# Two weight loads issued by ScalarE on its own queue instead of by SyncE

## The chip, the cores and the metric

The kernel runs on the 8 cores of one Trainium2 chip. Each core gets one sequence of the batch and its own copy of the weights, and no core talks to another. The time is device microseconds of the slowest core.

## The reference, cut to what matters

A macaron block over x of 8 x 1024 x 128: half a feed-forward layer with ternary weights, a mixer layer (short convolution, long convolution, gated feed-forward), and the same half feed-forward layer again. The change touches the weights of the feed-forward layer, W1 and W2:

```python
def _ternary(w):
    scale = jnp.maximum(jnp.mean(jnp.abs(w)), 1e-08)
    return jnp.clip(jnp.round(w / scale), -1.0, 1.0)

def ffn(x, W1, b1, W2, b2):              # W1 512x128, W2 128x512
    h = jnp.einsum('bsd,fd->bsf', x, _ternary(W1)) + b1
    h = jax.nn.gelu(h, approximate=False)
    return jnp.einsum('bsf,df->bsd', h, _ternary(W2)) + b2

x = x + 0.5 * ffn(layernorm(x), W1, b1, W2, b2)
x = x + mixer(layernorm(x), ...)         # short conv, FFT conv, gate, gelu MLP
x = x + 0.5 * ffn(layernorm(x), W1, b1, W2, b2)
```

The scale of a weight matrix is the mean of its absolute values, so no ternary weight exists before the whole matrix has been loaded.

## The kernel before, in words

A core holds its 1024 tokens as 8 tiles of 128 tokens in `xres` and works on 4 blocks of two tiles. The order on every engine is written out by hand, with semaphores between the engines.

SyncE (the block headed `block.sync`) issues all loads at the start on one queue, in this order: the first half of x (`xres[:, 0:half]`, called x0 here), w1 (`w1s`), w2 (`w2s`), the small constants (`sm`, which hold the biases and pole arguments), the second half of x, then `mixw`, `lp_rows`, `res_rows` and `mlpw`. Each load raises a semaphore of its own when the whole of it has landed.

What waits for these loads:

- VectorE waits at `x_loaded[0]` for x0, then does the layer norm statistics of two blocks (`stats`, L774 to L788), normalises block 0 (`ffn_norm`, L797), makes the thresholds for w1 (`weights_below`, L841 to L847) and the ternary w1 (`ternary`, L852).
- ScalarE loads its table for the activations (L610), fills half of `t_mat` with zeros (L612), waits for w1 and sums its absolute values (L616), and then the same for w2.
- TensorE keeps itself busy with products of ones (`keep_warm`, L444), waits for the sum of w1 (L450), then turns block 0 (L324), waits for the sum of w2 (L455), does 7 more products of ones, and only then the first layer of block 0 (`ffn_up`, L345 and L346).
- GpSimd waits for `sm` and does `q_all` (L1179), and behind it the inverse root of block 1 (L1132).

The first result that all of these flow into is the residual of block 0: `ffn_residual(0)`, the first instance of L829 on VectorE. What follows there goes on engine by engine without another wait for one of these loads.

Of the kernel before, what the change touches and what calls it, by code (L numbers as in the profile page):

```python
# [56 lines left out]
def macaron_core(nc, x, w1t, w2t, smalls, pole_rows, residue_rows, mix_w, mlp_w, out):  # L57
    with ExitStack() as ctx:
        def sb(name, shape, dt=F32):
            return ctx.enter_context(nc.sbuf_tensor(name, shape, dt))  # L60
# [11 lines left out]
        sm = sb("small_in", [P, SMALL_COLS])  # L72
        w1s, w2s, below = sb("w1_raw", [P, FF]), sb("w2_raw", [P, FF]), sb("below", [P, 2, FF])
# [191 lines left out]
        def out_pieces(i):  # L265
            tiles = span(i)
            return (tiles,) if i < NB - 1 else tuple(slice(t, t + 1) for t in range(tiles.start, tiles.stop))
# [6 lines left out]
        @block.sync  # L274
        def _(sp):
            half = TILES // 2
            sp.dma_start(xres[:, 0:half, :], x[:, 0:half, :]).then_inc(x_loaded[0], 16)
            for dst, src, loaded in ((w1s[:], w1t, w1_loaded), (w2s[:], w2t, w2_loaded), (sm[:], smalls, small_loaded)):
                sp.dma_start(dst, src).then_inc(loaded, 16)
            sp.dma_start(xres[:, half:TILES, :], x[:, half:TILES, :]).then_inc(x_loaded[1], 16)  # L280
            for dst, src, loaded in ((mixw[:], mix_w, mix_loaded), (lp_rows[:], pole_rows, poles_loaded),
                                     (res_rows[:], residue_rows, residues_loaded), (mlpw[:], mlp_w, mlp_loaded)):
                sp.dma_start(dst, src).then_inc(loaded, 16)


            sp.wait_ge(v_zeroed, 1)
            sp.wait_ge(v_ready, 1)
            for q in range(QUADS):
                rq = slice(q * C, (q + 1) * C)
                sp.dma_start(v_mat[rq, :, q * S:(q + 1) * S], v_all[rq]).then_inc(v_placed, 16)  # L290
            sp.wait_ge(impulse_ready, 1)
            sp.dma_start(impulse_dram[:, :], impulse[:]).then_inc(impulse_stored, 16)
            sp.wait_ge(q_zeroed, 1)
            sp.wait_ge(q_ready, 1)

            def place_q(h, quads):
                for q in quads:
                    rq = slice(h * HALF + q * S, h * HALF + (q + 1) * S)
                    sp.dma_start(q_mat[rq, :, q * C:(q + 1) * C], q_pairs[rq]).then_inc(q_placed, 16)  # L299

            place_q(0, range(QUADS // 2))

            sp.wait_ge(t_zeroed, 2)
            sp.wait_ge(impulse_stored, 16)
            for q in range(QUADS):
                rq = slice(q * C, (q + 1) * C)
                src = bass.AP(impulse_dram, q * C * HW, [[1, C], [HW, C], [1, C]])
                sp.dma_start(t_mat[rq, :, rq], src).then_inc(t_placed, 16)  # L308
            place_q(0, range(QUADS // 2, QUADS))
            place_q(1, range(QUADS))  # L310

            for i in range(NB):

                for tiles in out_pieces(i):
                    sp.wait_ge(resid_done, NB + i + 1 + tiles.start % T4)
                    sp.dma_start(out[:, tiles, :], xres[:, tiles, :]).then_inc(out_stored, 16)
            sp.wait_ge(out_stored, 16 * PIECES)
# [288 lines left out]

        @block.scalar
        def _(act):
            act.wait_ge(consts, 1)
            act.activation(warm[:, 0:1], ones_f[:, 0:1], ACT.Gelu)  # L610

# [702 lines left out]
```

## Time and profile before

| what | value |
|---|---|
| time, median of 3 runs | 90.78 us |
| the 3 runs | 89.03, 90.99, 90.78 us |
| profiled execution, slowest cores (0 and 5) | span 89.3 us |
| profiled execution, all cores | spans 85.1 to 89.3 us |
| busy share of the span, slowest core | PE 83%, DVE 78%, POOL 54%, ACT 52% |
| DMA, slowest core | 4.67 MB, mean 52 GB/s |

The profiled execution is one more execution than the three timed ones; its own time is known as the span of its slowest core, 89.3 us, between the lowest and the middle of the three. Times in the rows are microseconds from the start of the span of the core that they come from. The eight cores run the same program, so that where their rows differ, it is the loads and the clock that differed.

### The profile page before, as it was taken

To read this page: it belongs to the slowest core of one execution; us is meant where nothing else is said; L and a number is where in the kernel's file an instruction comes from. 1 tells how busy PE (TensorE), PEld (TensorE's weight loads), DVE (VectorE), ACT (ScalarE), POOL (GpSimd) and SP (SyncE) were. 2 spreads that over 40 slices of the span, in tenths; PEclk is the share of its full clock that TensorE was granted. 3 is DMA by queue.
4 is the path that set the end of the run, shared out by engine and by line. 5 is a ranking of instruction groups with operands and counts; after the bars stand their busy time and mean duration, and the time that the engine had idled before them with its cause. 6 is when DMAs were issued, how large, how long until landed. Compare 5 with 4: busy or idle time off the path is not lost.

```text
span 89.3 us, 2118 instructions; the slowest of 8 cores (85.1 to 89.3 us)
## 1 busy us (share of the span) xinstructions
PE 73.9 (83%) x776; PEld 62.0 (69%) x776; DVE 69.6 (78%) x207; ACT 46.5 (52%) x118; POOL 48.5 (54%) x69
## 2 busy tenths in 40 slices
PE   4923999786998792699969797998998999998970
PEld 2601767474997781598958775997997999686950
DVE  4519987989999999978159557688799888997770
ACT  6706126926899693448427001235823479866800
POOL 6403887748898389489991002077143113974900
PEclk9999555999999999999985985569999999999999
DMA  0949970000000045014672000000000000001103
GB/s 1 185 157 340 329 290 11 0 0 4 0 7 0 0 50 71 21 18 76 107 118 42 0 7 0 4 0 0 0 0 7 4 0 0 0 0 65 60 1 117
DMA packets 12666, 4.67 MB, mean 52 GB/s; under 512 B 10864, under 2 KB 11632, under 8 KB 12656
## 3 DMA queue, kind: packets, MB, share of 16 engines
q1 hardware_dynamic: 12656, 4.54, 21.2%
q8 instruction: 6, 0.10, 0.5%
q14 instruction: 4, 0.03, 0.1%
HBM read 3.46 MB, written 0.56 MB: 45 GB/s over the span
## 4 chain that ended last, share of the span: by engine, by line
DVE 36%; PE 27%; DMA 13%; SPq 7%; issue 6%; POOL 4%; ACT 3%; DVEq 0%
DMA xres<-x 6%; DVE xn L797 5%; DVE h_lo L823 5%; DVE bn L774 4%; SPq L299 4%; DMA q_mat<-q_pairs 3%; SPq L308 3%; PE bank L528 3%; PE bank L564 3%; PE bank L324 3%; DMA impulse_dram<-impulse 3%; PE banks L516 3%; DVE mv L780 2%; PE bank L444 2%; DVE impulse L879 2%
## 5 line engine op out<-in xcount | busy, mean ns | idle before, releaser
L1132 POOL TENSOR_TENSOR rstd<-var,mhalf 128x2 f32<-128x2 f32 x12 | 9.1, 756 | 16.7 <-DVE var L788 14.0
L444 PE MATMUL bank<-ones_h 128*128 128x256 f16 x47 | 10.7, 392 | 1.3 <-DVE ones_h L914 1.3
L1132 POOL TENSOR_TENSOR r_z<-z_ss,mhalf 128x2 f32<-128x2 f32 x4 | 2.9, 714 | 13.1 <-DVE sq L1024 7.9
L632 ACT ACTIVATE h<-banks,small_in 128x256 f32<-128x256 f32 x18 | 7.4, 483 | 2.8 <-PE banks L346 2.8
L375 PE MATMUL bank<-w_wide,h 128*128 128x128 f32 x48 | 8.8, 292 | 0.0
L444 PEld LDWEIGHTS bank<-ones_h 128*128 128x128 f16 x47 | 6.2, 141 | 3.3 <-DVE ones_h L914 1.3
L774 DVE BATCH_NORM_STATS2 bn<-xres 128x6 f32<-128x128 f32 x24 | 5.8, 282 | 3.2 <-DMA xres<-x 3.0
L734 ACT ACTIVATE g<-bank 112x256 f32<-112x256 f32 x12 | 4.6, 384 | 7.0 <-PE bank L552 6.3
L1149 POOL TENSOR_TENSOR h_lo<-h,h_hi 128x256 f16<-128x256 f32 x11 | 7.6, 698 | 0.4
L362 PE MATMUL bank<-w,h_hi 128*128 128x128 f16 x40 | 6.8, 221 | 1.0 <-DVE h_lo L823 0.9
L797 DVE TENSOR_SCALAR xn<-xres,mv,rstd 128x128 f32<-128x128 f32 x16 | 6.8, 467 | 0.5 <-POOL rstd L1132 0.4
L550 PE MATMUL bank<-zT_hi,l_hi 128*112 128x256 f16 x24 | 6.9, 288 | 0.0
L345 PE MATMUL banks<-xnT_hi,w 128*128 128x256 f16 x24 | 6.6, 305 | 0.3
L551 PE MATMUL bank<-zT_lo,l_hi 128*112 128x256 f16 x24 | 6.8, 285 | 0.0
L552 PE MATMUL bank<-zT_hi,l_lo 128*112 128x256 f16 x24 | 6.8, 284 | 0.0
L363 PE MATMUL bank<-w,h_lo 128*128 128x128 f16 x40 | 6.8, 219 | 0.0
L375 PEld LDWEIGHTS bank<-w_wide,h 128*128 128x128 f32 x48 | 6.6, 191 | 0.1
L346 PE MATMUL banks<-xnT_lo,w 128*128 128x256 f16 x24 | 6.5, 303 | 0.0
L564 PE MATMUL bank<-mlpw,gg 112*128 112x128 f32 x48 | 6.1, 277 | 0.3 <-DVE gg L1047 0.3
L823 DVE TENSOR_TENSOR h_lo<-h,h_hi 128x256 f16<-128x256 f32 x9 | 6.1, 676 | 0.1
L564 PEld LDWEIGHTS bank<-mlpw,gg 112*128 112x128 f32 x48 | 5.7, 192 | 0.6 <-DVE gg L1047 0.6
L404 PE MATMUL bank<-xinT_hi,wk_hi 128*128 128x256 f16 (+1 forms) x24 | 5.4, 266 | 0.4 <-DVE xv L904 0.4
(167 smaller groups left out, 233.6 us busy)
## 6 DMA issues: line engine op xcount, KB each, us to landing
mlpw<-mlp_w SPq DMA_DIRECT2D x1, 592.0 KB, 9.4
mixw<-mix_w SPq DMA_DIRECT2D x1, 576.0 KB, 8.2
xres<-x SPq DMA_DIRECT2D x2, 256.0 KB, 6.5
t_mat<-impulse_dram SPq DMA_DIRECT2D x4, 128.0 KB, 3.5
out<-xres SPq DMA_DIRECT2D x3, 128.0 KB, 1.9
w_raw<-w1t SPq DMA_DIRECT2D x1, 256.0 KB, 5.9
w_raw<-w2t SPq DMA_DIRECT2D x1, 256.0 KB, 6.2
lp_rows<-pole_rows SPq DMA_DIRECT2D x1, 256.0 KB, 8.6
```

The source lines that it names most:

```text
L362: pe.matmul(o, h_hi[:, n % 2, f, cut], w2[:, f, :], start=False, stop=False)
L363: return pe.matmul(o, h_lo[:, n % 2, f, cut], w2[:, f, :], start=False, stop=last)
L375: pe.matmul(o, h32[:, n % 2, f, cut], w2_wide[:, f - NH, :], start=False, stop=False)
L444: pe.matmul(ps, ones_h[:, 0:P], ones_h[:], start=True, stop=True)
L550: pe.matmul(o, l12_hi[:, m, :], zT_hi[:, i % 2, :], start=True, stop=False)
L564: last = pe.matmul(o, gg[:, i, f, cut], l3[:, f, :], start=f == 0, stop=f == NG - 1)
L632: act.activation(h32[:, n % 2, f, :], ps, ACT.Gelu, bias=bias).then_inc(gelu_done, 1)
L774: last = dve.bn_stats(bn[:, which, t, :], xres[:, t, :])
L797: last = dve.tensor_scalar(dst[:, t, :], xres[:, tile, :], mv[:, which, tile, 0:1], rstd[:, which, tile:tile + 1], ALU.subtract, ALU.mult)
L823: dve.tensor_tensor(h_lo[:, n % 2, f, :], h32[:, n % 2, f, :], h_hi[:, n % 2, f, :], ALU.subtract)\
L1132: return pool.tensor_tensor(dst[:, at], src[:, at], mhalf[:, at], ALU.pow)
L1149: pool.tensor_tensor(h_lo[:, n % 2, f, :], h32[:, n % 2, f, :], h_hi[:, n % 2, f, :], ALU.subtract)\
```

## The change

The two loads of w1 and w2 leave the list of SyncE and become the first two instructions of ScalarE, on ScalarE's own DMA queue. Their sizes, destinations and semaphores are the same, and so is everything else.

```diff
             sp.dma_start(xres[:, 0:half, :], x[:, 0:half, :]).then_inc(x_loaded[0], 16)
-            for dst, src, loaded in ((w1s[:], w1t, w1_loaded), (w2s[:], w2t, w2_loaded), (sm[:], smalls, small_loaded)):
-                sp.dma_start(dst, src).then_inc(loaded, 16)
+            sp.dma_start(sm[:], smalls).then_inc(small_loaded, 16)
             sp.dma_start(xres[:, half:TILES, :], x[:, half:TILES, :]).then_inc(x_loaded[1], 16)
...
         @block.scalar
         def _(act):
+            for dst, src, loaded in ((w1s[:], w1t, w1_loaded), (w2s[:], w2t, w2_loaded)):
+                act.dma_start(dst, src).then_inc(loaded, 16)
             act.wait_ge(consts, 1)
             act.activation(warm[:, 0:1], ones_f[:, 0:1], ACT.Gelu)
```

## Rows read from the trace of the kernel before

**Rows 1.** Spans and mean granted TensorE clock of three cores

```profile
core 0: 89.3 us, clock 0.938
...
core 3: 87.9 us, clock 0.981
...
core 5: 89.3 us, clock 0.904
```

**Rows 2.** Chain that ended last, core 0: start us, length us, what

```profile
1.62 6.09 DMA w_raw<-w2t
...
9.10 1.52 PE bank L444 x7
...
22.29 0.42 DVE xres L829
```

**Rows 3.** Chain that ended last, core 5

```profile
0.73 5.71 DMA xres<-x
...
23.39 0.42 DVE xres L829
```

**Rows 4.** Chain that ended last, core 3

```profile
2.10 7.46 DMA small_in<-smalls
...
23.02 0.42 DVE xres L829
```

**Rows 5.** Chain that ended last, core 7

```profile
1.62 5.64 DMA w_raw<-w2t
...
8.45 0.80 PE bank L444 x7
...
20.89 0.42 DVE xres L829
```

**Rows 6.** Timeline of core 0: start, us, engine, line, operation [idle before <-releaser]

```profile
0.72 1.28 ACT L610 ACT_TABLE_LOAD   x1 [0.72 <-PEq L1307]
0.73 0.38 SPq L277 DMA_DIRECT2D xres<-x  x1
1.62 0.43 SPq L279 DMA_DIRECT2D w_raw<-w2t  x1
2.10 0.43 SPq L279 DMA_DIRECT2D small_in<-smalls  x1
2.13 1.89 ACT L612 ACTIVATE t_mat<-ones_f 128x2048 f32<-128x2048 f32 x1
3.47 0.49 DVE L774 BATCH_NORM_STATS2 bn<-xres 128x6 f32<-128x128 f32 x2
4.00 1.83 SPq L283 DMA_DIRECT2D res_rows<-residue_rows  x1
5.60 0.63 ACT L616 ACTIVATE below<-w_raw 128x512 f32<-128x512 f32 x1 [1.58 <-DMA w_raw<-w1t]
8.86 1.05 POOL L1179 TENSOR_TENSOR q_all<-small_in 128x512 f32<-128x512 f32 x1 [3.60 <-DMA small_in<-smalls]
```

**Rows 7.** Timeline of core 5

```profile
7.11 0.63 ACT L616 ACTIVATE below<-w_raw 128x512 f32<-128x512 f32 x1 [3.09 <-DMA w_raw<-w1t]
...
9.36 1.08 POOL L1179 TENSOR_TENSOR q_all<-small_in 128x512 f32<-128x512 f32 x1 [1.12 <-DMA small_in<-smalls]
```

**Rows 8.** DMA issues of core 0: KB each, us to landing

```profile
xres<-x SPq DMA_DIRECT2D x2, 256.0 KB, 5.0
...
w_raw<-w2t SPq DMA_DIRECT2D x1, 256.0 KB, 6.1
...
small_in<-smalls SPq DMA_DIRECT2D x1, 159.0 KB, 6.7
```

**Rows 9.** Windows of core 0; last three columns: PEclk, DMA share, GB/s

```profile
2.00:2.50 0.50, 0.50 (x4) 0.38 (x3) 0.50 (x1) 0.49 (x3) 0.50 (x1) 1.00 0.86 307
...
5.00:5.50 0.50, 0.13 (x1) 0.00 (x0) 0.47 (x4) 0.00 (x0) 0.25 (x1) 1.00 0.24 94
...
8.50:9.00 0.50, 0.48 (x3) 0.49 (x4) 0.27 (x2) 0.23 (x1) 0.14 (x1) 1.00 0.81 245
```

## The prediction

> **What bounds the kernel now.** I began with the spans of the cores [rows 1], since only the slowest core counts: cores 0 and 5 end together at 89.3 us, core 3 at 87.9. Then I read, for each of them, where the chain that ended last begins. It begins with a load each time, and each time with another one: w2 on core 0 [rows 2], x0 on core 5 [rows 3], the small constants on core 3 [rows 4]. On the way from these loads to the first residual (L829) the chain has work on it and no other load, and so has the rest. So whatever a load gains or loses here, the end gains or loses, until the next load is the late one. Such a price, from the landing of a load to the start of the first L829, is read from the core on which that load is the late one:
>
> - w2: landed 1.62 + 6.09 = 7.71, L829 at 22.29: 14.58 us [rows 2]. On core 7 it is 20.89 - 7.26 = 13.63 us [rows 5]. The seven warming products between them show why: 1.52 us on core 0, 217 ns each, against 0.80 us on core 7, 114 ns each. That is the granted clock at its lower and its upper level.
> - x0: landed 0.73 + 5.71 = 6.44, L829 at 23.39: 16.95 us [rows 3].
> - the small constants: landed 2.10 + 7.46 = 9.56, L829 at 23.02: 13.46 us [rows 4].
>
> Check on core 0, where all landings can be read [rows 6]: x0 had landed by 3.47 (VectorE starts on it without an idle time), w1 at about 5.58, w2 at 7.71, the small constants at about 8.79. The prices give 20.4 for x0, 22.3 for w2 and 22.3 for the small constants, and 22.29 was measured. So w2 and the small constants are equally late there, x0 has 1.9 us to spare, and one load that comes sooner alone gives nothing.
>
> **The transfers.** One queue serves its loads in order, so landing times are read as bytes: x0, w1 and w2 are 256 KB each, the small constants 159 KB [rows 8]; they have landed when 256, 512, 768 and 927 KB are in. The engines that move the bytes are 0.86 busy when only the first loads are in flight (307 GB/s), and 0.81 at 8.5 us [rows 9]. Between, at 5.0 to 5.5, there is a lull (0.24, 94 GB/s) in which all issues up to the eighth had been given; the eighth itself stands 1.83 us at SyncE [rows 6]. So the loads are behind the transfers and not behind the issues: SyncE gives out 256 KB each 0.48 us, some 530 KB per us, which is more than the 307 that are moved.
>
> **The change part by part.**
>
> 1. Removed from SyncE: two issues of 0.43 us with the gaps, so that every later load there is issued about 0.93 us sooner (the small constants at 1.17 instead of 2.10 [rows 6]; the second half of x and the four big loads likewise). Worth nothing by itself, since the bytes ahead are what they wait for.
> 2. Added to ScalarE: two issues. The trace has none there; the nearest row is SyncE's, 0.43 us [rows 6], so 0.9 us in front of the table load, which then ends at 2.9 instead of 2.0, and the zeros of `t_mat` end at 4.9 instead of 4.02. Cover: ScalarE idles 1.58 us on core 0 and 3.09 us on core 5 before w1 [rows 6, 7]. Nothing on the path up to an issue of 0.8 us on core 0; beyond it, w1's sum comes later by twice the excess, since there are two issues. It can't gain.
> 3. Moved: the order of the bytes. The engines are one pool and already busy, so each byte of w1 that is moved sooner takes the place of one of x0. The trace has one queue for all loads and so can't show how two share. The ends: SyncE's queue in front as far as the old order has it (no change), or ScalarE's in front (x0 only after 768 KB). I take equal sharing, as it lies between and the rows of the two kinds of load have the same length for x0, w1 and w2. Then x0 and w1 are both in at 512 KB, and w2 and the small constants (128 rows each, side by side) both at 927 KB: x0 lands where w1 did, w2 where the small constants did, the other two stay.
>
> The sum with the lower clock:
>
> - Core 0: x0 5.58 + 16.95 = 22.53; w2 8.79 + 14.58 = 23.37; so L829 goes from 22.29 to 23.37, +1.1 us, and the core ends at 90.4.
> - Core 5: x0 at w1's 7.06 + 16.95 = 24.01; w2 at 9.29 [rows 7] + 14.58 = 23.87; +0.6 us against 23.39, end 89.9.
> - Core 3: w2 9.56 + 14.58 = 24.14, +1.1 us, end 89.0.
>
> The slowest is core 0 with 90.4 against 89.3: +1.1 us, or 1.2%. The profiled execution is 1.5 us below the median of the runs; laid on the median the sum is 90.78 + 1.1 = 91.9 us. With the upper clock on core 0 the w2 price is 13.63, which gives 22.42, under x0's 22.53: +0.2 us. That is the low end of this term.
>
> Who stands behind w2: on TensorE the sum of w2 (L455) is ahead of seven warming products and the whole first layer of block 0, though that layer needs w1 alone. So a late w2 delays a product that doesn't use it.
>
> A rule of the Trainium skill bears on step 3 (DMA: Bandwidth & Descriptors, section Queues, rings and completion order): each DMA engine takes turns between the queues that have work for it, a packet at a time. By that the sum is the +1.1 us above; no row here shows two load queues at once. The same page (section Issuing engines are not separate DMA queues) holds that loads from several engines share the same DMA engines and that only issue time is saved, which speaks against the first rival below.
>
> **The rivals.**
>
> - Two queues move more. If the lull at 5 us [rows 9] came from the one queue being full (the eighth issue stands 1.83 us), SyncE has two loads fewer to hold and the lull goes: about 1 us is won on everything behind it, w2 is back at 7.8 on core 0, and the time is as before, 90.8. If the early rate also rises, then 927 KB at 307 GB/s from about 2.0 are in at 5.1: w2 asks for 19.7 and x0, at 512 KB or 3.7, for 20.7, 1.6 us under 22.29; core 5 wins 2.7. The time is then about 88.9. For: the lull and the standing issue meet in time. Against: the engines are 0.81 to 0.86 busy on both sides of it, and a standing issue follows from transfers that stand as well as the other way round.
> - The loads of ScalarE go in front (slower). If the new queue is served first, x0 lands after 768 KB, at w2's 7.71 on core 0: 7.71 + 16.95 = 24.66, +2.4 us, 93.2 on the median. It decides as soon as more than w1 passes x0. A table load of 1.28 us ahead of the two issues is the same size by another way: w1 and w2 start 1.3 us later and share with the second half of x and the longer rows of `mixw`, and w2 is the late one. For: nothing holds x0 ahead any longer. Against: both queues start at the same time, at 0.72 and 0.73 us, so x0 has at least an equal start.
> - The change does nothing: the old order stays, x0 in front, w1 and w2 next, because SyncE's first issue is as early as ScalarE's and the small constants are small. Then 90.8.
>
> **How the numbers follow.** Equal sharing 0.55 (91.9; 91.0 to 92.5 with the clock), the lull gone or the order unchanged 0.17 (90.8), more throughput 0.09 (88.9 and below), ScalarE's loads in front or late 0.19 (93.2). A measurement of this kernel can tell about 2% from no change: below 88.96 and above 92.6. Faster takes the throughput case, 0.09; slower takes the case in front, and a part of equal sharing in which the spread of the runs (1.9 us over three) carries it past, 0.25; the rest, 0.66, is within 2%. The range leaves out the full throughput case and half of the case in front: 89.3 to 93.2.
>
> **What would show it.** In the profile after: a second queue with 0.5 MB; issues on ScalarE of some 0.4 us ahead of the table load; x0 landing within 0.3 us of w1 and w2 within 0.3 us of the small constants; on the slow cores a chain that begins with w2 or x0, not with the small constants; L829 near 23.4 on a core like core 0. Wrong: x0 landing at 3.5 with w1 sooner than 5.6, or no window below 100 GB/s before 8 us (then two queues do move more), or x0 landing behind w2.

## The result and the profile after

The changed kernel took 90.92 us (median of 21 runs, 90.04 to 92.87); the kernel before, run beside it, 90.51 us (21 runs, 88.28 to 91.63). The medians differ by 0.4 us; the ratio is 1.0214 [1.0164, 1.0264]. In two later groups of runs, with the kernel before beside it each time, the ratio was 1.0125 [1.0063, 1.0188] and 1.0207 [1.009, 1.0324]. All three intervals lie above 1, so the change makes the kernel slower. The ratios are formed from undisturbed runs alone (in the first group fifteen of the changed kernel, mean 90.73 us, against 88.83 for the kernel before, which is the mean of its four lowest), the medians from all runs, and the trace of run e5 below is from a disturbed run. Over all 21 runs the means are 91.03 and 90.26 us, 0.8 us apart, so the size is less certain than its interval says.

Spans and mean granted clock of three cores after; they answer to [rows 1].

```profile
core 0: 87.6 us, clock 0.981
...
core 3: 89.3 us, clock 0.904
...
core 5: 88.3 us, clock 0.981
```

The slowest core is now core 3, and it isn't the one with the latest front: the first residual (the first L830 on VectorE, which was L829 before) comes at 20.25 us there and at 21.76 on core 5. From that residual to its end core 3 takes about 69.0 us, core 5 66.5 and core 0 66.3; core 0 of the kernel before, at a clock of 0.938, took 69.3. So what lies behind the front differs by some 3 us from core to core, and in these rows it is the cores with the lower clock that take longer there.

The issues are where the change put them. Timeline of core 0 after: start, us, engine, line, operation. Lines are one or two off from those of before.

```profile
0.72 0.42 ACTq L609 DMA_DIRECT2D w_raw<-w1t  x1
0.72 0.38 SPq L277 DMA_DIRECT2D xres<-x  x1
1.16 0.42 SPq L278 DMA_DIRECT2D small_in<-smalls  x1
1.17 0.46 ACTq L609 DMA_DIRECT2D w_raw<-w2t  x1
1.65 1.28 ACT L611 ACT_TABLE_LOAD   x1 [1.65 <-PEq L1308]
3.06 1.89 ACT L613 ACTIVATE t_mat<-ones_f 128x2048 f32<-128x2048 f32 x1
6.47 0.49 DVE L775 BATCH_NORM_STATS2 bn<-xres 128x6 f32<-128x128 f32 x2 [2.98 <-DMA xres<-x]
6.65 0.63 ACT L617 ACTIVATE below<-w_raw 128x512 f32<-128x512 f32 x1 [1.70 <-DMA w_raw<-w1t]
...
8.36 0.63 ACT L617 ACTIVATE below<-w_raw 128x512 f32<-128x512 f32 x1 [0.99 <-DMA w_raw<-w2t]
```

These rows answer to [rows 6]. The two issues cost 0.42 and 0.46 us on ScalarE, the table load begins at 1.65 instead of 0.72, and the zeros of `t_mat` end at 4.95. ScalarE still waits 1.70 us for w1, so that delay is covered. What has moved is x0: on this core VectorE waits 2.98 us for it, where it had no wait before, and starts 0.18 us ahead of the start on w1.

The page of the changed kernel shows the second queue, with the 0.52 MB of the two loads. DMA queues: packets, MB, share of 16 engines.

```profile
q1 hardware_dynamic: 12368, 4.01, 19.5%
q10 hardware_dynamic: 288, 0.52, 2.2%
```

The chains of the changed kernel begin with x0 on six cores and with w2 on two. Three of them, start, length, what; they answer to [rows 2 to 4]. Core 0:

```profile
0.72 5.72 DMA xres<-x
...
23.62 0.42 DVE xres L830
```

Core 2:

```profile
0.73 5.19 DMA xres<-x
...
23.09 0.42 DVE xres L830
```

Core 6:

```profile
1.16 6.09 DMA w_raw<-w2t
...
21.62 0.42 DVE xres L830
```

From the landing to the residual that the chain shows it is 23.62 - 6.44 = 17.18 us for x0 on core 0, 23.09 - 5.92 = 17.17 on core 2 (forecast price 16.95 [rows 3]), and 21.62 - 7.25 = 14.37 for w2 on core 6 (14.58 [rows 2]). On these cores the prices carry over from one program to the other within 0.23 us; what changed is the landings.

Windows of core 0 after: the last three columns are the clock, the DMA share and GB/s; they answer to [rows 9].

```profile
2.00:2.50 0.50, 0.50 (x4) 0.38 (x3) 0.50 (x1) 0.50 (x1) 0.50 (x1) 1.00 0.65 156
4.00:4.50 0.50, 0.50 (x5) 0.31 (x4) 0.00 (x0) 0.50 (x1) 0.00 (x0) 1.00 0.70 85
4.50:5.00 0.50, 0.50 (x3) 0.14 (x1) 0.00 (x0) 0.45 (x1) 0.00 (x0) 1.00 0.33 53
5.00:5.50 0.50, 0.12 (x1) 0.00 (x0) 0.00 (x0) 0.00 (x0) 0.00 (x0) 1.00 0.72 192
8.50:9.00 0.50, 0.18 (x1) 0.00 (x0) 0.50 (x1) 0.50 (x2) 0.50 (x1) 1.00 1.02 338
```

The window from 5.0 to 5.5 moves more than before (192 GB/s against 94), but the lull is still there on this core and has come sooner: it lies from 4.0 to 5.0, with 85 and 53 GB/s. In the kernel before it began half a microsecond later on the same core, in the window ahead of the one of [rows 9]:

```profile
4.50:5.00 0.50, 0.50 (x3) 0.15 (x1) 0.47 (x4) 0.00 (x0) 0.47 (x1) 1.00 0.74 33
```

The first window is slower (156 against 307). Taken together nothing was won: ScalarE starts on w1 at 5.81 us on the mean of the eight cores, against 5.86 before, and at that time x0 and w1, 512 KB, are in. From 1 to 8 us the core moves 202 GB/s on the mean of the eight cores in this profile, and 199 and 203 in the two later profiles of the changed kernel; with all loads on one queue it is 187 in the kernel before and 201, 206 and 209 in e3, e7 and e8.

The mean over the eight cores says it best. Each number is the start of the first instruction that waits for the load (an upper end of its landing where that engine was busy); the last two columns are the first residual.

| us, mean of 8 cores | x0 | w1 | w2 | small constants | first residual | latest core |
|---|---|---|---|---|---|---|
| before | 4.33 | 5.86 | 7.39 | 8.55 | 19.69 | 21.07 |
| after | 5.56 | 5.81 | 7.78 | 7.56 | 20.43 | 21.76 |
| after, second group | 6.16 | 6.37 | 8.53 | 8.22 | 21.08 | 22.31 |
| after, third group | 6.21 | 6.40 | 8.28 | 8.07 | 20.99 | 22.01 |

The kernel before was traced once. Three other profiles with all loads on SyncE's queue (e3, e7 and e8) put x0 at 4.51, 4.28 and 4.47, so its later start in the changed kernel isn't an accident of that one trace.

### The profile page after: what moved, and what is told of

It reads as the page before. It is cut to its first block, busy times and chain, and to the rows that moved or that the text cites. A ratio compares the mean times of both kernels' runs of the same rounds, so it can differ in the third digit from the quotient of the medians.

```text
span 89.3 us, 2118 instructions; the slowest of 8 cores (84.8 to 89.3 us)
## 1 busy us (share of the span) xinstructions
PE 73.0 (82%) x776; PEld 62.1 (70%) x776; DVE 69.3 (78%) x207; ACT 46.5 (52%) x118; POOL 48.8 (55%) x69
## 4 chain that ended last, share of the span: by engine, by line
DVE 37%; PE 27%; DMA 12%; SPq 8%; issue 5%; POOL 4%; ACT 3%; DVEq 0%
DVE xn L798 6%; DMA xres<-x 5%; DVE h_lo L824 5%; DMA q_mat<-q_pairs 5%; DVE bn L775 4%; SPq L307 4%; PE bank L443 4%; SPq L298 4%; PE bank L563 3%; PE bank L323 3%; PE bank L527 3%; PE banks L515 3%; DMA impulse_dram<-impulse 3%; DVE mv L781 2%; DVE impulse L880 2%
## 5 line engine op out<-in xcount | busy, mean ns | idle before, releaser
L798 DVE TENSOR_SCALAR xn<-xres,mv,rstd 128x128 f32<-128x128 f32 x16 | 7.3, 500 | 0.2 <-POOL rstd L1133 0.2
L323 PE MATMUL bank<-ident,xn 128*128 128x128 f32 x16 | 3.8, 326 | 3.0 <-DVE xn L798 2.7
```

The costliest lines, as they stand in the source:

```text
L798: last = dve.tensor_scalar(dst[:, t, :], xres[:, tile, :], mv[:, which, tile, 0:1], rstd[:, which, tile:tile + 1], ALU.subtract, ALU.mult)
```

## The experiments

**Theory 1:** two queues that start together share the same transfers; x0 lands when 512 KB are in instead of 256, and its lateness is the cost. **Theory 2:** the later landing of w2 is the cost. **Theory 3:** the two issues delay ScalarE's own work. Each group of runs had the kernel before beside it, and its times (median, and ratio with interval where one could be formed) go against that.

| run | us | before beside it | ratio |
|---|---|---|---|
| e1 w1 alone on ScalarE | 90.96 | 90.20 | 1.0085 [1.0039, 1.0131] |
| e2 w2 alone on ScalarE | 91.44 | 90.20 | none |
| e3 tiny issues on ScalarE | 90.51 | 90.20 | 1.0043 [0.9996, 1.009] |
| e4 changed kernel again | 90.77 | 90.20 | 1.0125 [1.0063, 1.0188] |
| e5 changed, issues held | 92.20 | 89.66 | none |
| e6 changed, sum of w2 later | 91.31 | 89.66 | 1.0184 [1.0129, 1.024] |
| e7 before, sum of w2 later | 90.13 | 89.66 | 1.0023 [0.9981, 1.0065] |
| e8 before, sum of w2 and root moved | 89.99 | 89.66 | 1.0023 [0.9973, 1.0072] |
| e9 as e8, x0 in two pieces | 91.33 | 89.78 | none |
| e10 x0 alone on ScalarE | 91.47 | 89.78 | 1.0199 [1.0085, 1.0313] |
| e11 changed kernel, third time | 91.22 | 89.78 | 1.0207 [1.009, 1.0324] |

**e1, w1 alone on ScalarE's queue.**

```diff
+            for dst, src, loaded in ((w2s[:], w2t, w2_loaded), (sm[:], smalls, small_loaded)):
+                sp.dma_start(dst, src).then_inc(loaded, 16)
...
+            act.dma_start(w1s[:], w1t).then_inc(w1_loaded, 16)
```

> Only w1 goes to ScalarE's queue; w2 stays behind x0 on SyncE's. Theory 1 (the first half of x shares with a weight load and is the late one): x0 and w1 land within 0.3 us of each other at 5 to 7 us, as in the changed kernel, the chain begins with x0 on most cores, and the time is that of the changed kernel, 0.4 to 1 us above the kernel before. Theory 2 (w2 landing later is what costs): w2 is again third in order, 768 KB, so the time is that of the kernel before within 0.3 us. Theory 3 (the two issues on ScalarE delay its own work): one issue is half of the cost, +0.2 to +0.5 us.

x0 landed late (mean start 5.92) beside w1, while w2 was on time (mean 7.07, sooner than the 7.39 of the kernel before); seven of eight chains begin with x0. The time is 0.76 us above the kernel before. So a cost is there without a late w2, which theory 2 doesn't allow. Whether it is the whole cost isn't shown: the interval overlaps that of e4 in the same group and lies below that of the first measurement. Core 1, timeline:

```profile
6.88 0.49 DVE L775 BATCH_NORM_STATS2 bn<-xres 128x6 f32<-128x128 f32 x2 [3.38 <-DMA xres<-x]
7.07 0.63 ACT L617 ACTIVATE below<-w_raw 128x512 f32<-128x512 f32 x1 [2.62 <-DMA w_raw<-w1t]
```

**e2, w2 alone on ScalarE's queue.**

```diff
+            for dst, src, loaded in ((w1s[:], w1t, w1_loaded), (sm[:], smalls, small_loaded)):
+                sp.dma_start(dst, src).then_inc(loaded, 16)
...
+            act.dma_start(w2s[:], w2t).then_inc(w2_loaded, 16)
```

> Only w2 goes to ScalarE's queue, so that x0 shares with w2 and w1 comes behind x0 on SyncE's queue. Theory 1: x0 lands at about 512 KB, 5 to 7 us, next to w2; w1 lands after it, at about 768 KB, 6.5 to 7.5 us, and by the price of w1 read on core 6 of the kernel before (landed 6.63, first residual at 22.60, 15.97 us) it is the late one: 0.8 to 1.6 us above the kernel before. Theory 2: w2 is early, so the time falls below the kernel before by 0.3 us or more. Theory 3: half of the changed kernel's cost.

x0 is late again (mean start 5.89) and w1, now behind it on SyncE's queue, later still (mean 7.18). Four chains begin with w1, three with x0, one with the small constants; the median is 1.24 us above the kernel before, the size that theory 1 had, but no ratio could be formed, so that the time alone decides nothing. w2 itself lands early (4.3 us after its issue on core 0, so at about 5.0), but ScalarE sums w1 first and gets to w2 only at 7.81 on the mean, later than the 7.39 of the kernel before; so an early sum of w2 wasn't tried. x0 is late beside w2 as it is beside w1.

**e3, two tiny loads issued by ScalarE, the others as before.**

```diff
+            for n in range(2):
+                act.dma_start(tiny[0:16, n, :], smalls[0:16, 0:8]).then_inc(tiny_loaded, 16)
             act.wait_ge(consts, 1)
...
+            act.wait_ge(tiny_loaded, 32)
```

> All loads stay on SyncE's queue as before; ScalarE issues two loads of 16 rows of 32 bytes to a scratch tile in the same place, so that only the time of the issues and the shift of the table load are tested. Theories 1 and 2: table load at 1.6 to 1.7 instead of 0.72, zeros of t_mat until 4.9, and no change of the time (within 0.3 us). Theory 3: the time rises by as much as in the changed kernel.

Core 1, timeline of ScalarE:

```profile
0.72 0.88 ACTq L611 DMA_DIRECT2D tiny<-smalls  x2
1.63 1.28 ACT L613 ACT_TABLE_LOAD   x1 [1.63 <-PEq L1311]
2.93 0.20 ACT L613 ACTIVATE warm<-ones_f 128x1 f32<-128x1 f32 x1
3.04 1.89 ACT L615 ACTIVATE t_mat<-ones_f 128x2048 f32<-128x2048 f32 x1
6.88 0.63 ACT L619 ACTIVATE below<-w_raw 128x512 f32<-128x512 f32 x1 [1.95 <-DMA w_raw<-w1t]
```

The issues take the same 0.88 us, the table load moves by the same 0.9, and the wait for w1 swallows it (1.95 us are left). The first residual stays at 19.55 on the mean (19.69 before). The ratio doesn't differ from 1; its upper end, 0.9%, doesn't exclude that a part of the cost lies here, but the rows show none.

**e4 and e11, the changed kernel again.**

> The changed kernel once more, beside the others on the same chip, as their yardstick. Theory 1 and 2: 0.4 to 1.9 us above the kernel before; on at least five cores the chain that ended last begins with x0, and x0 and w1 land within 0.3 us of each other.

> The changed kernel once more beside these. Theory 1: 0.4 to 1.5 us above the kernel before, x0 within 0.3 us of w1 on all cores.

Within the expected sizes. In both x0 starts 0.17 to 0.26 us ahead of w1 on all cores. In the run of e4 six chains begin with x0 and two with w2, in that of e11 all eight with x0. The front is later in all three profiles of the changed kernel: the first residual is 0.7 to 1.4 us later on the mean of the cores, and 0.7 to 1.2 on the latest core.

**e5, ScalarE's issues behind its table load and first activation.**

```diff
-            for dst, src, loaded in ((w1s[:], w1t, w1_loaded), (w2s[:], w2t, w2_loaded)):
-                act.dma_start(dst, src).then_inc(loaded, 16)
             act.wait_ge(consts, 1)
             act.activation(warm[:, 0:1], ones_f[:, 0:1], ACT.Gelu)
+            for dst, src, loaded in ((w1s[:], w1t, w1_loaded), (w2s[:], w2t, w2_loaded)):
+                act.dma_start(dst, src).then_inc(loaded, 16)
```

> The changed kernel with ScalarE's two issues behind its table load and its first activation, at about 2.2 us instead of 0.72, so that x0 is alone on the DMA engines for about 1.5 us. Theory 1 (x0 is late because it shares from the start): x0 lands 0.5 us or more sooner than in the changed kernel on the mean of the cores (there 5.6 to 6.2), and no longer within 0.3 us of w1, which comes at 6 to 7.5; the chain begins with x0 on at most three cores. The time is then set by w1 and w2 and between 0.5 below and 1 above the changed kernel. Rival (a second queue in itself makes x0 slow, whatever its order): x0 lands as late as in the changed kernel and beside w1.

The issues came at 1.30 and 1.72, not at 2.2: ScalarE gave them out while its table was still loading. On the mean even these 0.6 us are enough. Core 0, timeline:

```profile
0.72 1.28 ACT L609 ACT_TABLE_LOAD   x1 [0.72 <-PEq L1308]
1.30 0.38 ACTq L612 DMA_DIRECT2D w_raw<-w1t  x1
1.72 0.45 ACTq L612 DMA_DIRECT2D w_raw<-w2t  x1
...
3.72 0.49 DVE L775 BATCH_NORM_STATS2 bn<-xres 128x6 f32<-128x128 f32 x2 [0.23 <-DMA xres<-x]
...
7.50 0.63 ACT L617 ACTIVATE below<-w_raw 128x512 f32<-128x512 f32 x1 [3.38 <-DMA w_raw<-w1t]
...
10.97 0.63 ACT L617 ACTIVATE below<-w_raw 128x512 f32<-128x512 f32 x1 [2.74 <-DMA w_raw<-w2t]
```

x0 starts at 4.61 on the mean, nearly as before (4.33), no chain begins with it any more, and w1 and w2 pay for it: 7.66 and 9.51 on the mean. On every core w1 starts 1.77 us or more behind x0. So it is not a second queue as such that makes x0 late, as far as one trace tells, but that the other queue begins at the same time; on cores 1, 5 and 7 x0 still starts at 5.46 to 6.11. No ratio could be formed for this run, so I take the landings from its one trace and no verdict from its time (92.20 us).

**e6, the changed kernel with the sum of w2 behind the first layer of block 0.**

```diff
-            pe.wait_ge(abs_summed, 2)
-            pe.matmul(ps_abs[1], ones_f[:], absum[:, 1:2], start=True, stop=True).then_inc(abs_total, 1)
             keep_warm(ps_x2, 7)
             pe.wait_ge(w1_ready, 1)
             for f in range(NF):
                 ffn_up(0, f)
+            pe.wait_ge(abs_summed, 2)
+            pe.matmul(ps_abs[1], ones_f[:], absum[:, 1:2], start=True, stop=True).then_inc(abs_total, 1)
```

> The changed kernel with TensorE's sum of w2 moved behind the first layer of block 0, which doesn't need it. Theory 1 (x0 is the late load): the chain begins with x0 on at least six cores and the time is that of the changed kernel within 0.3 us. Theory 2 (w2 is the late load, as the forecast's sum for the slowest core had it): 0.5 to 1.1 us below the changed kernel.

All eight chains begin with x0, and the ratio, 1.0184, lies among the three of the changed kernel. Chain of the slowest core, core 0:

```profile
0.73 5.67 DMA xres<-x
...
23.84 0.42 DVE xres L830
```

With the sum of w2 off the path the kernel is still 1.3 to 2.4% slower than the kernel before, so a late w2 isn't what the cost consists of: theory 2 is out.

**e7 and e8, the kernel before with the same move, and with the inverse root of block 1 moved too.** The diff of e7 is that of e6; e8 adds:

```diff
             ffn1_root(0)
+            ffn1_root(1)
             pool.wait_ge(small_loaded, 16)
...
-            ffn1_root(1)
             bias_parts()
```

> The kernel before with the same move of the sum of w2. In its profile the cores 0, 4 and 7 began with w2, the others with the small constants, x0 or w1. Theory 1: no chain begins with w2 any more; the small constants are equally late by the prices, so the time falls by 0 to 0.4 us. Theory 2: it falls by 0.5 us or more.

> The kernel before with the sum of w2 moved and, on GpSimd, the inverse root of block 1 put ahead of the multiplication that waits for the small constants. By the prices only x0 and w1 stay as late loads: on a core like core 0 the first residual comes up to 1.5 us sooner, on one like core 5, where x0 is late, no sooner. Theory 1: the slowest core is one with a late x0, so 0.3 to 0.9 us below the kernel before, and the chain begins with x0 or w1 on all cores. Theory 2: 1 us or more below it.

e7 came out as theory 1 had it at the edge: no chain begins with w2 (five with the small constants, two with w1, one with x0), and the time didn't change. e8 is a miss: I expected 0.3 to 0.9 us, and the lower end of its ratio, 0.9973, is 0.24 us. One chain still begins with w2 and one with the small constants, four with w1, two with x0. It fits that the loads are so close to each other that the next one takes over.

**e9, as e8, with x0 in two loads of 128 KB.**

```diff
-            sp.dma_start(xres[:, 0:half, :], x[:, 0:half, :]).then_inc(x_loaded[0], 16)
+            sp.dma_start(xres[:, span(0), :], x[:, span(0), :]).then_inc(x_loaded[0], 16)
+            sp.dma_start(xres[:, span(1), :], x[:, span(1), :]).then_inc(x_loaded[2], 16)
...
             for i in range(NB // 2):
+                if i == 1:
+                    dve.wait_ge(x_loaded[2], 16)
```

> The kernel before with the sum of w2 and the inverse root moved as in the run before this, and x0 loaded in two pieces of 128 KB, so that VectorE starts the statistics of block 0 when the first is in. All loads on SyncE's queue. Theory 1 (x0 is the late load of the slowest core): on cores with a late x0 up to 0.9 us (the statistics of one block, two of the steps of 0.49 us) lies beside the second piece, so 0.2 to 0.8 us below the kernel before, if the shorter rows of 1 KB do not move slower. Theory 2: within 0.3 us of the kernel before.

A miss the other way: the median is 1.55 us above the kernel before, with no ratio. The first piece is in on time (seven cores start without an idle time at 3.41), but the second comes at 4.8 to 6.3 where VectorE waits for it, w1 starts at 6.83 on the mean instead of 5.86, and all eight chains begin with w1. Asked for in two pieces with rows of 1 KB, the 256 KB of x0 take longer than in one piece with rows of 2 KB; how much of that is the shorter row and how much the added issue isn't separated. Nor does the front account for the time here: on the mean the first residual comes at 20.06 (19.69 before), and on the latest core at 20.49, sooner than the 21.07 of the kernel before.

**e10, the mirror: x0 alone on ScalarE's queue.**

```diff
-            sp.dma_start(xres[:, 0:half, :], x[:, 0:half, :]).then_inc(x_loaded[0], 16)
...
+            act.dma_start(xres[:, 0:TILES // 2, :], x[:, 0:TILES // 2, :]).then_inc(x_loaded[0], 16)
```

> The mirror of the change: x0 alone goes to ScalarE's queue, all other loads stay on SyncE's, w1 first among them. Theory 1 (two queues that start together share by rows, whichever engine issues): x0 and w1 land within 0.3 us of each other at 5 to 7 us, w2 at 6.5 to 7.5, chain from x0 on at least five cores, and the time 0.4 to 1 us above the kernel before. Rival (what is issued by ScalarE is served first): x0 lands at 3.5 to 4 on most cores, sooner than w1, and the time is that of the kernel before or below it.

Core 4, timeline:

```profile
7.25 0.63 ACT L616 ACTIVATE below<-w_raw 128x512 f32<-128x512 f32 x1 [2.81 <-DMA w_raw<-w1t]
7.44 0.49 DVE L774 BATCH_NORM_STATS2 bn<-xres 128x6 f32<-128x128 f32 x2 [3.95 <-DMA xres<-x]
```

x0 and w1 land together again with the engines exchanged, here w1 first, by 0.2 to 0.4 us on six of the cores and by 0.7 and 1.0 us on cores 7 and 5 (I had expected 0.3 at most), with x0 at 6.46 on the mean; all eight chains begin with x0. The median is 1.69 us above the kernel before, more than the 0.4 to 1 that I had expected. ScalarE's queue isn't served first.

## Why the prediction was right or wrong

- *The issues aren't what the loads wait for:* right. With the small constants issued 0.94 us sooner and two queues open, 512 KB were in at the same time as before (5.81 against 5.86 us).
- *ScalarE's two issues are covered:* right in size (0.42 and 0.46 us, 0.43 forecast) and in place; e3 shows the cover.
- *Equal sharing, x0 where w1 was:* right on the mean of the cores (x0 at 5.56 to 6.21 where w1 was at 5.86), and the step that carries the result. After, x0 is the load that starts the chain on six cores; e1 shows a cost with x0 late and w2 on time, e5 gives x0 back its place on the mean with 0.6 us of lead. The rule of the Trainium skill that I set beside it (DMA: Bandwidth & Descriptors, Queues, rings and completion order: the engines take turns between queues) agrees with these runs: x0 and w1 start their users within 0.26 us of each other on all cores in e4 and e11, within 0.49 in the first profile, and within 1.03 in e10. The other rule of that page (Issuing engines are not separate DMA queues: only issue time is saved) agrees on the gain, which was none; the loss comes from the order of arrival, which changed with it.
- *w2 and the small constants both at the old 8.79 us, w2 the late load on the slowest core:* wrong in size and in the name of the load. This is the term of the sum that was mis-sized. On the mean w2 starts at 7.78, 8.53 and 8.28 in the three profiles (7.39 before; the forecast put it at the old 8.55 of the small constants), and the small constants came sooner, at 7.56, 8.22 and 8.07, where they were to stay. x0's term on core 0 was mis-sized too: it landed at 6.44, not 5.58. The forecast for the residual there was 23.37 by w2; it came at 23.62, by x0. That the sum held by another load is luck; e6 shows that w2 wasn't it. Why SyncE's small constants finish ahead of ScalarE's w2 these runs don't separate. Equal shares counted in bytes and not in rows would give that order, as SyncE's queue has 256 + 159 = 415 KB up to the small constants and ScalarE's 512 KB up to w2; this is an estimate that no run tried.
- *The residual that the prices end at* isn't that of block 0, as I called it. The chain shows the second L829, of block 1; the first is 2.31 us sooner on core 0 of the kernel before:

```profile
19.98 0.41 DVE L829 SCALAR_TENSOR_TENSOR xres<-bank,xres 128x256 f32<-128x256 f32 x1
...
22.29 0.42 DVE L829 SCALAR_TENSOR_TENSOR xres<-bank,xres 128x256 f32<-128x256 f32 x1
```

  The distance is the same on cores 3 and 5 (23.02 - 20.71, 23.39 - 21.07), so the differences stand.
- *The two prices of w2:* the seven products took 217 and 114 ns, but that isn't the granted clock at its two levels. Over the stretch of the products the profile gives 1.00 on core 0 (9.10 to 10.60) and 0.88 on core 7 (8.40 to 9.30). Why they took twice as long on core 0 stays open. The low end of the forecast rested on core 7's price of 13.63; after, the two chains that begin with w2 (cores 6 and 7) have products of 1.52 and 1.51 us and prices of 14.37 and 14.66.
- *The time:* +1.1 us or 1.2% was forecast; the three ratios are 2.1%, 1.25% and 2.1%, and the medians of the three groups lie 0.4, 0.6 and 1.4 us apart. The direction came true, the range held the median, and x0's sharing is shown. I also laid a span on a median: the profiled execution of the changed kernel took 91.08 us for a span of 89.3, so 1.8 us lie outside the span. By the same 1.8 us the profiled execution of the kernel before took about 91.1 us (an estimate), above its three runs and not between them.
- *Whatever a load gains or loses here, the end gains or loses:* wrong core by core. Core 0 was to end at 90.4 us, core 5 at 89.9 and core 3 at 89.0; they ended at 87.6, 88.3 and 89.3. On core 0 the residual came 1.33 us later and the end 1.7 us sooner, at a clock of 0.981 where it had been 0.938. Both profiled executions have a slowest core of 89.3 us. So which core is the slowest hangs on what follows the front as much as on the loads, and that a sum for core 0 comes near the time of the kernel is partly luck. On the mean a cost does show: in the runs behind the ratio of the second group the mean span of the eight cores is 87.4 us after and 86.9 before, at mean clocks of 0.957 and 0.958. The latest first residual is 0.7 to 1.2 us later; how much of that reaches the slowest core isn't shown. That more cores are late (first residual after 20.5 us on two of eight before, on four, five and five after) may add to it; that is argued, not shown.
- *The rivals:* ScalarE in front is out (e10), and so is the old order, as x0 lands beside w1. More throughput is out too: x0 and w1 are in at 5.81 against 5.86 us, and up to 8 us two queues moved no more than one did in e3, e7 and e8. One sign that I had named for it did appear in part: on five of the eight cores after, no half microsecond from 2.5 to 8.0 is below 100 GB/s, where all eight had one before. A rarer lull was thus not a higher rate. The sum of that rival was also off: 90.78 - 1.6 is 89.2 us, not 88.9.

## What to carry to other kernels

When the start of a kernel is bound by transfers and its loads are queued in the order of need, one queue is a priority list: a second queue that starts with it doesn't add a rate here, it takes the priority of the first load away. A price holds up to the point where it was read; what the end makes of it has to be read on the core that ends last, which can be another one after the change. Before moving loads, price each load from its landing to a common later point, on the cores where it is the late one; where the prices make several loads equally late, taking one of them off the path wins nothing (e7, e8). A short head start kept the order on the mean of the cores (e5: 0.6 us), but the loads that were held back then share with all that comes behind.

## What the runs showed of the hardware that was not expected

- Of two neighbouring cores one often gets its first load clearly later. It is the same one in e1, e2, e4, e10 and e11: cores 1, 3, 4 and 6 late, 0, 2, 5 and 7 early; in the first profile of the changed kernel it is the other one of each pair. In e11 the starts on x0 are 7.05, 7.09, 7.15 and 6.76 us against 5.79, 5.25, 5.22 and 5.33. From 1 to 8 us the early cores of e11 move 244 to 246 GB/s and the late ones 153 to 170, which makes 397 to 416 for each pair. That the two share one source fits this and isn't shown. The slowest core of e11 (core 4, 89.8 us) is one of the late four.
- ScalarE gives out a DMA issue that stands behind an activation while the table load of that activation still runs (1.30 us, with the table load from 0.72 to 2.00 and the activation at 2.02, e5).
- 256 KB asked for in two pieces of shorter rows put the next load 0.97 us later (w1 starts at 6.83 against 5.86 us, e9; in e3, e7 and e8 it is 6.11, 5.55 and 6.02).
